# Query turning moved to other steps, and eight PSUM banks dealt out as 3 score, 2 output, 1 mixing, 2 work

## What was changed

The steps of the rope products, latents and flips are other ones; GpSimd's rotation and addition have steps of their own and wait for the split of an older pair, since the high and low halves of a query are now made per head at 3 and 1 steps ahead of it. The first score tile of a head waits for the turned query alone. Three banks hold scores, two hold work. The row swaps are issued one head at a time, and the tokens of batch 1 are loaded in the first stage.

```diff
 LAG_H, LAG_L = (4, 5), (6, 7)
 MIXED_TURN, PROJECT = 20, 24
-LATENT_STEPS, FLIP_STEPS = (9, 17, 25, 33), (21, 29, 37, 41)
-LAG_Q = 2
-ROPE_STEP, NOPE_STEP, LAG_ROTATE, LAG_ADD = -18, -10, 3, 1
-QUERY_H, QUERY_L = (-5, -5), (-4, -4)
+LATENT_STEPS, FLIP_STEPS = (5, 13, 21, 29), (19, 27, 35, 39)
+LAG_Q = 3
+ROPE_STEP, NOPE_STEP, ROTATE_STEP, ADD_STEP = -22, -10, -12, -8
+QUERY_H, QUERY_L = -3, -1
 TANH_STEP, GATE_STEPS, OUT_STEPS = 44, (46, 50), (17, 18)
 BY_TENSOR, BLOCKS = 2, ((0, 3), (3, 6), (6, 10))
...
     engine.wait_ge(keep["s_latents_split"], done + 1)
-def swap_rope_rows(sp, keep, copied, n):
+def swap_rope_rows(sp, keep, copied, n, heads=(0, 1)):
     sp.wait_ge(*copied)
     half = ROPE // 2
-    for first in range(0, P, ROPE):
+    for first in (ROPE * hh for hh in heads):
         for a, b in ((first, first + half), (first + half, first)):
             sp.dma_start(keep["rope_swap"][a:a + half, n % 2, :], keep["rope_rows"][b:b + half, n % 2, :]) \
                 .then_inc(keep["s_swapped"][n % 2], 16)
...
 def rotate(engine, keep, n):
     rows, swap = keep["rope_rows"][:, n % 2, :], keep["rope_swap"][:, n % 2, :]
+    if n >= 2:
+        engine.wait_ge(keep["s_queries_split"], 2 * (n - 1))
     engine.wait_ge(keep["s_swapped"][n % 2], 4 * 16 * (n // 2 + 1))
     engine.tensor_tensor(rows, rows, keep["cos_turned"][:, :], ALU.mult)
     engine.tensor_tensor(swap, swap, keep["sin_turned"][:, :], ALU.mult).then_inc(keep["s_query_products"], 1)
...
     rows, swap, qt = keep["rope_rows"][:, n % 2, :], keep["rope_swap"][:, n % 2, :], keep["qt"]
     engine.wait_ge(*copied)
     engine.wait_ge(keep["s_query_products"], n + 1)
+    if n >= 2:
+        engine.wait_ge(keep["s_queries_split"], 2 * (n - 1) + 1)
     engine.tensor_tensor(qt[KV_LORA:, n % 2, 0, :], rows[KV_LORA:], swap[KV_LORA:], ALU.add)         .then_inc(keep["s_first_turned"], 1)
     engine.wait_ge(keep["s_first_turned"], n + 1)
     engine.tensor_tensor(qt[0:ROPE, n % 2, 1, :], rows[0:ROPE], swap[0:ROPE], ALU.add).then_inc(keep["s_queries_turned"], 1)
...
                         sp.dma_start(rows[:, :, hh, :], table.rearrange("(t p) f -> p t f", p=P)).then_inc(s_tables, 16)
             if e == EXPERTS - 1:
                 swap_rope_rows(sp, keep, (s_work_hi, number["rope", 0] + 1), 0)
+                sp.wait_ge(*keep["first_latents"])
+                for stored in s_xt:
+                    sp.wait_ge(stored, 16 * 2 * KD * TILES // 2)
+                for part in range(2):
+                    for k in range(KD):
+                        sp.dma_start(fp(xs[:, part, k, :]), xt_dram[:, part, k, SEQ:2 * SEQ]).then_inc(s_xs, 16)
                 sp.wait_ge(s_w1s, FT * EXPERTS)
                 swap_rope_rows(sp, keep, (s_work_hi, number["rope", 1] + 1), 1)
...
     aside = sb("aside", [P, TILES, DIM])
-    score_bank, out_bank, mix_bank = bank[0:2], bank[2:4], bank[4]
-    WORK = (5, 6, 7)
+    score_bank, out_bank, mix_bank = bank[0:3], bank[3:5], bank[5]
+    WORK = (6, 7)
     s_gate = sem("gate_loaded")
     s_tanh = sem("tanh_ready")
...
         return (s_work_hi, n + 1) if jobs[n][0] in BY_SCALAR else (s_work_free, freed[n])
-    def head_of(s, steps):
-        for hh, first in enumerate(steps):
-            n, rest = divmod(s - hh * TILES - first, 2 * TILES)
-            if rest == 0 and 1 <= n < BATCH * PAIRS:
-                return n, hh
-        return None
+    def head_of(s, first):
+        h, rest = divmod(s - first, TILES)
+        return divmod(h, 2) if rest == 0 and 2 <= h < HEAD_COUNT else None
+    def pair_at(s, first):
+        n, rest = divmod(s - first, 2 * TILES)
+        return n if rest == 0 and 2 <= n < BATCH * PAIRS else None
     def keys_of(t):
         return (t + 1) * P
...
         def load_tokens(b, piece):
-            sp.wait_ge(*((s_work, number["latent", b - 1, TILES - 1] + 1) if b > 1 else keep["first_latents"]))
+            sp.wait_ge(s_work, number["latent", b - 1, TILES - 1] + 1)
             part, k = divmod(piece, KD)
             sp.dma_start(fp(xs[:, part, k, :]), xt_dram[:, part, k, b * SEQ:(b + 1) * SEQ]).then_inc(s_xs, 16)
...
             first = b * SEQ + half * SEQ // 2
             return of[first:first + SEQ // 2, :].rearrange("(t p) d -> p t d", p=P)
-        def swap(n):
+        def swap(n, heads=(0, 1)):
             if n < BATCH * PAIRS:
-                swap_rope_rows(sp, keep, (s_work_hi, number["rope", n // PAIRS, n % PAIRS] + 1), n)
-        for piece in range(2 * KD):
-            load_tokens(1, piece)
+                swap_rope_rows(sp, keep, (s_work_hi, number["rope", n // PAIRS, n % PAIRS] + 1), n, heads)
         sp.wait_ge(keep["s_zst"], 32 * EXPERTS)
-        swap(2)
+        for n in (2, 3):
+            swap(n)
         for b in range(BATCH):
             for h in range(HEADS):
                 n = HEADS * b + h
...
                     sp.wait_ge(s_hi, 2 * (n + 1))
                     sp.dma_start_transpose(turned[:, h % 4, 0:SPAN, :], split[:, h % 2, 0, :]) \
                         .then_inc(s_hi_turned[h % 2], 16)
-                    if n % 2 == 0:
-                        swap(n // 2 + 3)
+                    if n % 2 == 0 and n >= 2:
+                        swap(n // 2 + 3, (1,))
                     sp.wait_ge(s_lo, 4 + 2 * (n + 1))
                     sp.dma_start_transpose(turned[:, h % 4, SPAN:2 * SPAN, :], split[:, h % 2, 1, :]) \
                         .then_inc(s_lo_turned[h % 2], 16)
+                    if n % 2 == 1:
+                        swap((n + 7) // 2, (0,))
                 if h in STORE_HEADS and b > 0:
                     half = STORE_HEADS.index(h)
                     sp.wait_ge(s_result, 2 * (b - 1) + half + 1)
...
     def gpsimd(pool):
         for s in range(STEPS):
-            for lag, of in ((LAG_ROTATE, "rope"), (LAG_ADD, "nope")):
-                for n in at_step[s - lag] if s >= lag else []:
-                    kind, b, at = jobs[n]
-                    if kind == of == "rope":
-                        rotate(pool, keep, PAIRS * b + at)
-                    elif kind == of:
-                        add_rotated(pool, keep, (s_work_hi, n + 1), PAIRS * b + at)
+            n = pair_at(s, ROTATE_STEP)
+            if n is not None:
+                rotate(pool, keep, n)
+            n = pair_at(s, ADD_STEP)
+            if n is not None:
+                add_rotated(pool, keep, (s_work_hi, number["nope", n // PAIRS, n % PAIRS] + 1), n)
             for n in at_step[s]:
                 kind, b, at = jobs[n]
                 if kind == "latent":
                     root(pool, keep, (s_work_hi, n + 1), TILES * b + at, at)
+                    if b >= 2:
+                        pool.wait_ge(s_mix, 4 + HEADS * (b - 1))
                     normed(pool, keep, TILES * b + at, b, at)
             b = s // UNITS
             if s % UNITS in OUT_STEPS and b > 0 and s < STEPS - 1:
...
             u = s - LAG_E
             if 0 <= u < UNITS * BATCH:
                 h, t = u // TILES, u % TILES
-                act.wait_ge(s_scores_free, 2 + u + 1)
+                act.wait_ge(s_scores_free, 3 + u + 1)
                 span = probs[:, h % 2, home(t)]
                 act.activation(span, span, ACT.Exp, scale=-1.0, bias=neg_max[:, t:t + 1]).then_inc(s_probs, 1)
             for n in at_step[s]:
...
                 ins = dve.tensor_tensor(mt_l[:, at % 2, :], ps[:, :], fp(mt_h[:, at % 2, :]), ALU.subtract)
             ins.then_inc(s_work_free, 1)
-        for free, count in ((s_scores_free, 2), (s_probs, 4), (s_mix_free, 1), (s_out, 2), (s_lo, 4)):
+        for free, count in ((s_scores_free, 3), (s_probs, 4), (s_mix_free, 1), (s_out, 2), (s_lo, 4)):
             dve.sem_inc(free, count)
         dve.wait_ge(keep["s_mask_made"], 2)
...
                     dve.wait_ge(s_lo, 2 * (h + 1))
                 dve.wait_ge(s_scores, s + 1)
                 dve.wait_ge(s_probs, s + 1)
-                dve.tensor_tensor_reduce(out=probs[:, h % 2, home(t)], in0=score_bank[s % 2][:, 0:N],
+                dve.tensor_tensor_reduce(out=probs[:, h % 2, home(t)], in0=score_bank[s % 3][:, 0:N],
                                          in1=mask[:, SEQ - N:SEQ], scale=-SCALE, scalar=-NEG,
                                          op0=ALU.add, op1=ALU.min, accum_out=neg_max[:, t:t + 1]) \
                     .then_inc(s_scores_free, 1)
...
                     if jobs[n][0] == "latent":
                         b, t = jobs[n][1:]
                         scale_queries(dve, keep, TILES * b + t, t)
-            if head_of(s, QUERY_L):
-                query_lo(dve, keep, *head_of(s, QUERY_L))
             h = mixing_at(s - 1)
             if h is not None:
                 dve.wait_ge(s_mix, 4 + h + 1)
...
                                   heads[:, :, 0:KV_LORA],
                                   inv_sums[:, h % 4, :].unsqueeze(2).to_broadcast([P, TILES, KV_LORA]),
                                   ALU.mult).then_inc(s_mix_free, 1)
```

(10 more changed lines are left out.)

## The computation

```python
xn = _layernorm(x)                                     # 8 x 512 x 256
q = rmsnorm(xn @ q_a_w.T, q_a_ln_w) @ q_b_w.T          # latent of 192, then 16 heads of 128 + 64
kv_a = xn @ kv_a_w.T                                   # latent of 64, and a rope key of 64 for all heads
q_rope = q_rope * cos + rotate_half(q_rope) * sin      # the same for k_rope
...
scores = einsum('bhqd,bhkd->bhqk', q_full, k_full) * SCALING     # causal mask, softmax
out = einsum('bhqk,bhkd->bhqd', softmax(scores), v)
s = out.transpose(0, 2, 1, 3).reshape(B, S, NH * D_V) @ o_w.T
g = silu(ffn(xn))                                      # 8 experts of 64 tokens a batch, 256 -> 1024 -> 256
return x + s * g
```

## Where the time went without the edit

| what | value |
|---|---|
| median of three executions | 1136.31 us (1134.81 to 1144.88) |
| the profiled execution | 1130.42 us, its span 1128.6 us |
| granted TensorE clock, mean | 0.958 |
| TensorE busy | 973.5 us (86%) |
| VectorE busy | 942.1 us (83%) |
| ScalarE busy | 769.7 us (68%) |
| GpSimd busy | 642.0 us (57%) |
| GpSimd per pair: two products, two additions (means) | 1359, 1699, 1529 and 1615 ns |

### Profiler output for the unedited kernel

One profiled execution on the slowest core, in us unless ns is written; L12 is line 12 of the kernel. 1 busy time (PEld: TensorE's weight loads), 2 busy tenths in 40 slices (PEclk: granted clock), 3 DMA queues, 4 the chain that ended last, 5 costly groups with the idle time before them and its releaser, 6 DMA issues.

```text
span 1128.6 us, 25008 instructions
## 1 busy us (share of the span) xinstructions
PE 973.5 (86%) x8627; PEld 840.7 (74%) x8627; DVE 942.1 (83%) x2277; ACT 769.7 (68%) x1635; POOL 642.0 (57%) x689
## 2 busy tenths in 40 slices
PE   5999999996889888888788888888888898889887
PEld 4888889775777777777676776777777777777766
DVE  6978786565898789988887878888889797989997
ACT  3544555455787677777787767777777676778775
POOL 3334237248755785688467635874586467644640
PEclk9999999998999899999999889998999898999999
DMA  9577654135587577857776668567767684668684
GB/s 311 161 242 227 211 174 146 47 91 95 107 166 162 100 141 152 173 108 155 135 153 112 132 128 169 109 135 146 159 112 154 129 166 97 150 113 155 133 154 97
DMA packets 414926, 163.80 MB, mean 145 GB/s; under 512 B 348880, under 2 KB 400976, under 8 KB 414800
## 3 DMA queue, kind: packets, MB, share of 16 engines
q1 hardware_dynamic: 413888, 161.81, 66.4%
q10 hardware_dynamic: 912, 0.39, 0.1%
HBM read 46.01 MB, written 16.78 MB: 56 GB/s over the span
## 4 chain that ended last, share of the span: by engine, by line
PE 40%; DVE 16%; issue 8%; POOL 7%; ACT 5%; DMA 3%; SPq 2%; DVEq 0%; POOLq 0%; ACTq 0%
PE bank L306 13%; PE bank L334 11%; PE bank L1448 7%; DVE probs L1312 6%; DVE split L1343 5%; PE bank L1427 5%; DMA rope_swap<-rope_rows 3%; POOL rope_swap L277 2%; POOL rope_rows L276 2%; SPq L268 2%; DVE qt_l L300 2%; PE bank L1002 1%; PE bank L985 1%; POOL rms L221 1%; PE bank L1408 1%
## 5 line engine op out<-in xcount | busy, mean ns | idle before, releaser
L1261 ACT ACTIVATE probs<-probs,neg_max 128x128 f32<-128x128 f32 (+3 forms) x512 | 282.5, 560 | 134.7 <-DVE neg_max L1312 132.6
L1312 DVE CUSTOM_DVE_ANT_0 probs<-bank,mask 128x128 f32<-128x128 f32 (+3 forms) x512 | 247.7, 485 | 81.4 <-PE bank L306 76.6
L1343 DVE SCALAR_TENSOR_TENSOR split<-probs,split 128x768 f16<-128x768 f32 x252 | 262.3, 1041 | 0.0
L306 PE MATMUL bank<-keyt_h,qt_h 128*128 128x256 f32 (+2 forms) x384 | 154.4, 402 | 115.6 <-DVE neg_max L1312 114.9
L286 POOL TENSOR_TENSOR qt<-rope_rows,rope_swap 64x512 f32<-64x512 f32 x64 | 97.9, 1529 | 186.5 <-ACT qt L364 151.6
L1275 ACT ACTIVATE split<-probs 128x768 f16<-128x768 f32 x252 | 184.5, 732 | 0.0
L306 PEld LDWEIGHTS bank<-keyt_h,qt_h 128*128 128x128 f32 x384 | 75.6, 197 | 144.2 <-DVE neg_max L1312 139.5
L1448 PE MATMUL bank<-lat,turned 128*128 128x65 f16 (+1 forms) x3840 | 151.7, 200 | 2.1 <-issue 2.0
L276 POOL TENSOR_TENSOR rope_rows<-rope_rows,cos_turned 128x512 f32<-128x512 f32 x64 | 87.0, 1359 | 114.1 <-DMA rope_swap<-rope_rows 113.7
L1448 PEld LDWEIGHTS bank<-lat,turned 128*128 128x128 f16 x3840 | 136.1, 102 | 9.0 <-issue 3.0
L306 PE MATMUL bank<-keyt_l,qt_h 128*128 128x256 f32 (+2 forms) x384 | 134.0, 349 | 0.0
(11 more groups left out here) (146 smaller groups left out, 2395.8 us busy)
## 6 DMA issues: line engine op xcount, KB each, us to landing
w_in<-in_L_ffn_w SPq DMA_DIRECT2D x16, 1024.0 KB, 6.4
rope_swap<-rope_rows SPq DMA_DIRECT2D x256, 64.0 KB, 2.0
xs<-xt_scratch SPq DMA_DIRECT2D x28, 256.0 KB, 3.3
x_in<-in_L_attn_hidden_states SPq DMA_DIRECT2D x8, 512.0 KB, 5.0
z_scratch<-z SPq DMA_DIRECT2D x16, 256.0 KB, 3.3
gate<-z_scratch SPq DMA_DIRECT2D x16, 256.0 KB, 3.3
aside<-in_L_attn_hidden_states SPq DMA_DIRECT2D x16, 256.0 KB, 3.3
out<-gate SPq DMA_DIRECT2D x16, 256.0 KB, 2.8
```

Of the source, the lines that this page charges most:

```text
L306: ins = pe.matmul(ps, a, w, start=(first and i == 0), stop=(last and i == 2))
L1261: act.activation(span, span, ACT.Exp, scale=-1.0, bias=neg_max[:, t:t + 1]).then_inc(s_probs, 1)
L1312: dve.tensor_tensor_reduce(out=probs[:, h % 2, home(t)], in0=score_bank[s % 2][:, 0:N], in1=mask[:, SEQ - N:SEQ], scale=-SCALE, scalar=-NE ...
L1343: dve.scalar_tensor_tensor(split[:, h % 2, 1, cols], probs[:, h % 2, cols], P_SCALE, split[:, h % 2, 0, cols], ALU.mult, ALU.subtract).the ...
```

## A guess before measuring

No attention engine was full; VectorE and TensorE waiting for each other in turn was taken as the bound. Of VectorE's 76.6 + 34.6 = 111 us of waits, 40 would go: 1136 - 40 = 1096 us, range 1068 to 1130.

## On the chip

The kernel now needs 5.9% less time.

The changed kernel takes 1069.77 us (median of four executions, 1067.91 to 1072.15) against 1135.56 us before: ratio 0.9407, 95% interval 0.9351 to 0.9463. The profiled span fell from 1128.6 to 1066.0 us; the mean granted TensorE clock was 0.958 and is 0.971. The time is inside the predicted range, at its lower end: 66 us went where 40 were forecast.

The account below looks back on a forecast made before the run.

Parts of the forecast that it names:

- The direction, the range and the size: Whole kernel: 1096 us, range 1068 to 1130, 40 us less than 1136; faster by over 1% given 0.76.
- The change removes no work.: Whole kernel: the engines' work stays; the 40 us come only from VectorE's 111 us of waits for scores and root.
- A third score bank lets TensorE run ahead, so VectorE waits less for scores.: Attention stage: TensorE runs one step further ahead, cutting VectorE's 76.6 us wait for score matmuls; no separate size given.
- The first score of a head no longer waits for the query's split.: Attention stage, TensorE's first score of each head: freed from waiting for the query's split; no separate size given.
- The root asked for a step later.: Attention stage: VectorE asks for GpSimd's root one step later, cutting its 34.6 us wait; no separate size given.
- The case against: GpSimd's turning ends where ScalarE must overwrite the rope rows, and two work banks stall TensorE.: Attention stage: ScalarE waits some 1.5 us in most of 62 pairs, TensorE stalls; about 1150 us; slower by over 1%: 0.10.

## Afterwards

### Why the prediction was right, and where its reasons were wrong

**The main cause.** The gain comes from two waits by which GpSimd starts each part of the query turning only after VectorE has made a low half of a query, together with the new steps that put a low half just ahead of that turning. With the two waits taken out of the changed kernel it took 1153.4 us instead of 1069.8, slower than before the change (1135.9). With the turning's operations replaced by memsets, each pair of which keeps GpSimd as long as one undisturbed operation (1259 ns) but reads no SBUF, and with no such waits, it took 1038.6 us; 75 low halves of queries ran there beside memsets alone, and none took over 0.56 us. So VectorE was held up by what GpSimd reads at the same time. The waits took 113.5 us from VectorE's busy time (975.0 to 861.5 us), practically all of it in two groups with two SBUF inputs: low halves of the queries (947 to 625 ns) and of the probabilities (1189 to 901 ns, a mean over two shapes).

The Trainium skill, page "SBUF — State Buffer", section "Who interferes with whom", says that a VectorE instruction with two SBUF inputs contends with a GpSimd instruction that reads SBUF, and not with one that only writes it. The runs agree on both halves: without the waits a low half of a query took 947 ns on average with GpSimd's turning as it is, and 571 ns with memsets in its place. VectorE's groups with one input in PSUM stayed at 486 and 424 ns before and after.

**Step by step.**

- *The direction, the range and the size.* Right: faster, 1069.8 us in a range of 1068 to 1130, but by 66 us where 40 were forecast, and mostly for another reason. The 40 us were to come out of VectorE's waits for the scores and for GpSimd's root, 111 us in sum; these fell by 18.5 us, and VectorE's idle time as a whole rose from 186.5 to 204.5 us. That the time still fell into the range, under 2 us above its lower end, is luck.
- *"The change removes no work."* Wrong, and this is the step of the reasoning that failed. It removes no instruction, but 80.6 us of VectorE's busy time between the kernels before and after, because instructions of the same shape no longer stand still behind GpSimd. The durations in the profile before held the hint: a low half of the queries took 545 ns at the least, 1300 in the median.
- *A third score bank lets TensorE run ahead, so VectorE waits less for scores.* Wrong. VectorE's wait for scores went from 76.6 to 89.8 us. The changed kernel with two score and three work banks took 1059.6 us, so the new banks cost some 10 us; the kernel before with the new banks alone took 1136.5 us, no change. TensorE's 115 us behind the masking pass did go, but with two score banks in the new order only 6.8 us of them are left too: they were a sign of a late VectorE.
- *The first score of a head no longer waits for the query's split.* The profile before lists no wait of TensorE for a low half of a query, so there was none to save. The split was also said to stand "still" one step ahead of the second score; in fact the low half moved from 4 steps ahead of its head to 1, and TensorE now waits 45.9 us for it.
- *The root asked for a step later.* VectorE's wait for it did go, from 34.6 to 2.9 us, but 25.3 us of waiting for ScalarE's high half of a turned result came in. Its worth was not measured alone; all of the change without the new banks and without the two waits gave 1131.0 us, ratio 0.9938, so it and the other moves of steps are together worth some 5 us. That kernel also had a granted clock of 0.990 against 0.958 before, so even the 5 us are not shown to be theirs.
- *The case against: GpSimd's turning ends where ScalarE must overwrite the rope rows, and two work banks stall TensorE.* Both waits are there. ScalarE waits 87.1 us for the addition, in 27 places; 1.5 us in each of 62 pairs, as forecast, would be 93. But it did not eat the gain, and it is not what the banks cost: with three work banks ScalarE waits 105.0 us and the kernel is 10 us faster. TensorE waits 47.8 us behind ScalarE's rope copy, against 7.7 with three work banks. How much of the 10 us is TensorE's wait and how much the granted clock (0.971, against 0.991 with three work banks) was not separated.

**What the waits need.** Put into the kernel before, without its steps changed, the same two waits moved nothing (1136.5 us, ratio 0.996): GpSimd was never held by them, and its additions still met the next low half (955 ns).

### What to carry to other kernels

Read the spread of an instruction's durations beside its mean: one shape with two durations, on an engine whose waits look harmless, can mean that something else on the chip holds it, and that loss is booked as busy time. Keep the shapes of a group apart first, and look at what ran beside the long ones. Where VectorE is near the limit and GpSimd has slack, let GpSimd start its SBUF reads right after VectorE's two-input instructions, by a wait that no data needs, and check in the trace that the wait really binds. Judge each part of a change alone: here one part was worth 84 us beside the others, and another cost 10.

### What the runs showed of the hardware that was not expected

A VectorE instruction of 128x384 from two SBUF inputs takes 0.55 us alone and up to 1.64 us beside GpSimd (kernel before). GpSimd is lengthened in turn: in the kernel before, its second product of the rotation took 1261 ns at the least and 1744 in the median; in the changed kernel the median is 1292 ns. GpSimd got long new waits (100.2 and 84.4 us for the low halves, in place of 151.6 us for ScalarE's copies and 113.7 us for the swapped rows), and the kernel became faster. With no read of the turning left the time was another 31 us below that of the change; how much of this is collisions that remained, how much GpSimd's shorter operations, and how much the granted clock (0.984 against 0.971, with a constant in place of the turned queries), stays open.
